# Attention kernel in slots: the product with the values and the side work moved one slot later relative to the scores

### What is the reference?

```python
# layer 0, per image (4 images, 128 channels, 4096 positions)
h = group_norm(x)                                  # 32 groups
q, k, v = h @ Wq + bq, h @ Wk + bk, h @ Wv + bv
attn = softmax(q @ k.T * C ** -0.5)                # 4096 x 4096
x = x + (attn @ v) @ Wo + bo
# layer 1, per token
t = tokens(x)
t = t + linear_window_attention(layernorm(t))      # no softmax; windows of 766 keys for 256 queries
p = softmax(layernorm(t) @ router_w + router_b)    # 8 experts, the best 2 kept, renormalised
t = t + sum over the 2 kept: p_e * (layernorm(t) @ expert_w[e] + expert_b[e])
```

### What was edited?

The product with the values, the projection of the values, the heads' copy, the residual load and all side work come one slot later relative to the scores; the queries are projected 6 slots ahead of their first scores in place of 7, which keeps their place in the side work. Apart from that, the gates are turned and stored in the side work's slot 15 in place of 14. The side's slot j thus falls on the scores' slot i with j = i + 4 (mod 16) in place of j = i + 5, so that the row totals, made in slots i = 3, 7, 11, 15, fall on j = 7, 11, 15, 3 in place of j = 8, 12, 0, 4.

```diff
     DELAY = 5
-    PV_START = 11
-    SIDE_START = 27
+    PV_START = 12
+    SIDE_START = 28
...
-    KEY_LEAD, QUERY_LEAD = 2, 7
-    VALUE_SLOT, STAT_SLOT, GROUP_SLOT, NORM_SLOT = 5, 1, 3, 5
+    KEY_LEAD, QUERY_LEAD = 2, 6
+    VALUE_SLOT, STAT_SLOT, GROUP_SLOT, NORM_SLOT = 6, 1, 3, 5
...
                     if j == 10:
                         exp_logits(n - 3)
-                    if j == 14:
+                    if j == 15:
                         store_gates(n - 3)
...
                     if j == 9:
                         router(n - 3)
-                    if j == 14:
+                    if j == 15:
                         turn_gates(n - 3)
```

### What does the profiler show before the change?

The page is one execution under the profiler, slowest core; times in us unless marked ns, Lnnn a source line. Parts: engine busy times, 40 slices in busy tenths (PEclk is TensorE's granted clock), DMA queues, the critical chain, the costliest instruction groups (busy, mean ns, idle before and its releaser), DMA issues.

```text
span 2160.3 us, 34936 instructions
## 1 busy us (share of the span) xinstructions
PE 2012.6 (93%) x11812; PEld 1281.8 (59%) x11903; DVE 1795.9 (83%) x3204; ACT 1600.7 (74%) x3122; POOL 682.2 (32%) x1704
## 2 busy tenths in 40 slices
PE   3889999999999999999999999999999999999876
PEld 1555566655666666665666666665566666666542
DVE  4888888897888888888888898888788888888834
ACT  3788877778777777788677888777787777788720
POOL 0122233332233333332233333333333333333332
PEclk9999999999999999999999999999999999999997
DMA  2698888776788878786678777787667877777810
GB/s 68 130 173 164 159 153 153 148 134 121 141 153 151 148 146 152 147 154 135 121 140 153 151 154 151 152 151 132 119 131 147 149 149 140 144 147 146 155 32 15
DMA packets 1083173, 297.47 MB, mean 138 GB/s; under 512 B 1068156, under 2 KB 1070684, under 8 KB 1082996
## 3 DMA queue, kind: packets, MB, share of 16 engines
q1 hardware_dynamic: 1080224, 293.94, 72.5%
q10 hardware_dynamic: 2772, 1.31, 0.2%
HBM read 18.35 MB, written 8.39 MB: 12 GB/s over the span
## 4 chain that ended last, share of the span: by engine, by line
PE 61%; DVE 18%; ACT 7%; DMA 6%; issue 6%; POOL 1%; SPq 0%; DVEq 0%; POOLq 0%; ACTq 0%
PE psS L958 18%; PE ps L1060 10%; DVE probs L706 7%; PE psO L976 7%; PE psO L978 7%; PE psO L977 7%; DMA turned_p<-split 6%; DVE split L716 5%; PE ps L1014 3%; ACT probs L461 2%; PE ps L1004 2%; PE ps L1056 2%; ACT split L472 2%; PE ps L997 1%; PE ps L1032 1%
## 5 line engine op out<-in xcount | busy, mean ns | idle before, releaser
L461 ACT ACTIVATE probs<-psS,nb,sc 128x1024 f32<-128x1024 f32 x512 | 614.8, 1201 | 235.8 <-DVE probs L706 234.2
L706 DVE TENSOR_SCALAR_CACHE_REDUCE probs<-psS,nsc 128x1024 bf16<-128x1024 f32 x512 | 655.0, 1279 | 146.2 <-PE psS L958 142.8
L716 DVE SCALAR_TENSOR_TENSOR split<-probs,weight,split 128x1024 f16<-128x1024 f32 x512 | 660.0, 1289 | 27.8 <-ACT split L472 21.7
L976 PE MATMUL psO<-turned_p,vh 128*128 128x256 f16 x2048 | 558.7, 273 | 34.3 <-DMA turned_p<-split 32.3
L472 ACT ACTIVATE split<-probs,weight 128x1024 f16<-128x1024 f32 x512 | 585.4, 1143 | 5.4 <-DMA turned_p<-split 2.0
L978 PE MATMUL psO<-turned_p,vl 128*128 128x256 f16 x2048 | 558.8, 273 | 0.0
L977 PE MATMUL psO<-turned_p,vh 128*128 128x256 f16 x2048 | 558.7, 273 | 0.0
L958 PE MATMUL psS<-kh,qh 128*128 128x512 f16 x1024 | 304.9, 379 | 10.4 <-ACT probs L461 7.9
L958 PE MATMUL psS<-kh,ql 128*128 128x512 f16 x1024 | 304.6, 379 | 0.0
L958 PE MATMUL psS<-kl,qh 128*128 128x512 f16 x1024 | 304.6, 379 | 0.0
L976 PEld LDWEIGHTS psO<-turned_p,vh 128*128 128x128 f16 x2048 | 200.8, 98 | 127.0 <-ACT zg L479 36.0
(11 more groups left out here) (175 smaller groups left out, 2433.2 us busy)
## 6 DMA issues: line engine op xcount, KB each, us to landing
h<-x_in SPq DMA_DIRECT2D x32, 256.0 KB, 3.9
turned_p<-split SPq DMA_TRANSPOSE x512, 4.3
tt<-x_in SPq DMA_DIRECT2D x32, 256.0 KB, 3.8
out<-ob SPq DMA_DIRECT2D x32, 256.0 KB, 3.3
ew_s<-expert_w ACTq DMA_DIRECT2D x1, 512.0 KB
wkv_s<-l_wkvT ACTq DMA_DIRECT2D x1, 128.0 KB
bkv_s<-l_bkv_rows ACTq DMA_DIRECT2D x1, 128.0 KB
turned_p<-c_sel ACTq DMA_DIRECT2D x1, 96.0 KB
```

The lines of the kernel that those rows point to most:

```text
L461: nc.scalar.activation(probs[:, k % RP, :], bank("scores", k), ACT.Exp, scale=sc[:, :], bias=nb[:, t % 2, g:g + 1], accum_out=rowsum[:, t ...
L706: v.tensor_scalar(probs[:, k % RP, 0:KG // 2].bitcast(bf16), bank("scores", k), nsc[:, :], None, ALU.mult, ALU.min, accum_out=nb[:, t % 2, ...
L716: v.scalar_tensor_tensor(split[:, k % RH, 1, :], probs[:, k % RP, :], weight[:, t % 2, g:g + 1], split[:, k % RH, 0, :], ALU.mult, ALU.sub ...
L976: mm(dst, vh[:, kt, :], high, start=(kt == 0), stop=False)
```

### What were the times without the change?

| what | before |
|---|---|
| median of 3 runs | 2163.72 us (2162.27 to 2164.16) |
| the profiled execution | 2162.18 us |
| its span | 2160.3 us |
| TensorE matmul (PE) busy | 2012.6 us, 93% |
| VectorE (DVE) busy | 1795.9 us, 83% |
| ScalarE (ACT) busy | 1600.7 us, 74% |
| GpSimd (POOL) busy | 682.2 us, 32% |
| mean granted TensorE clock | 0.991 |
| DMA queue with the turns | 72.5% of 16 engines |

### What was predicted before the run?

TensorE was taken to bound the kernel where the change acts, in slots that carry an expert. The sum was 2163.7 - 54 + 93 + 4 + 3 = 2210 us, given as 2206 for small regained waits; range 2170 to 2230 us.

### Did it help?

Change in run time: +3.0%.

The changed kernel took 2229.36 us (median of 4 runs, 2227.5 to 2229.48) against 2163.17 us before: the ratio is 1.0304, 95% interval 1.0286 to 1.0322. It is 66 us slower. The last scores of the profiled execution start at 2033.1 us before and 2095.9 us after, and from there to the end it is 127.2 and 131.6 us. So 62.8 us of the longer span lie in the steady part and 4.4 us in the drain.

What follows compares the result with a forecast made beforehand.

Steps and rivals of the forecast that it cites:

- The stall at the root, and its way to TensorE: Side slot 3: VectorE idles 4.1 us for the row total behind GpSimd's root; TensorE waits 2.9 us, 93 us in 32 chunks.
- The 4 us more for the first three chunks: First three chunks, without experts, are bound nearer to VectorE and may pay the full 4.1 us stall: 4 us more.
- The stall at the tie-breaking: Slot 11: the total falls behind the tie-breaking on GpSimd, a stall of about 1 us that TensorE's slack should take.
- The gain of 54 us from the two waits of TensorE: TensorE's waits for the turned block (32.3 us) and the gates (26.0 us): 54 us of the 58 gone.
- The drain: End of the kernel: grows by one slot less the slot saved at the front, about 3 us.

### Why was the prediction right in direction and near in time, and where its terms were wrong?

The forecast was 2206 us, slower by 43 us, within 2170 to 2230; measured 2229.36 us, slower by 66 us, at the range's upper edge. The main cause of the measured outcome is that GpSimd makes the row totals too late, which the prediction named, but priced in one of two places only: with the shift, the fourth row total of a chunk falls into the slot in which GpSimd has the layer norm root, and the second into that of the tie-breaking, and GpSimd works its program in order. VectorE's wait for the total rose from 25.4 to 129.7 us by it. With GpSimd's three small sums put ahead of that side work in both slots, and nothing else changed, the kernel took 2152.0 us in place of 2229.36 us, faster than before the change (2163.59 us beside it). A part of the loss, an estimate of about 12 us at most, came by way of TensorE's granted clock: 0.991 in the mean before, 0.986 after, and 0.990 with both mended. The forecast had no term for it, and it is inside the savings told below. Term by term:

- **The stall at the root, and its way to TensorE: right in mechanism, sized too large.** The prediction put it at 97 us (2.9 us in each of 32 chunks and 4 us more). Mending that slot alone gave 51.5 us (2177.82 us), and 57.8 us when slot 11 was mended already (2209.76 against 2152.0 us). The mis-sized term is the root's length. In the timeline of before that it was read from, the time from VectorE's seed for the root to GpSimd's total was 5.3 us (951.44 to 956.77); in the timeline of after it is 4.3 us (916.37 to 920.68). VectorE idles 3.15 us there in place of the 4.1 us forecast and TensorE 1.71 us in place of 2.9. The section on the hardware shows where that microsecond lay. The 4 us more for the first three chunks are not shown by any run by themselves.
- **The stall at the tie-breaking: seen, and held to be free; this is the step that failed.** The prediction said that about 1 us of VectorE's idleness there "TensorE's slack there should take". The stall was 1.07 us in the chunk shown, as forecast, but it did not end in slack: three slots later ScalarE's copy of the heads, for which TensorE must wait before it starts the next chunk's product with the values, came late. Mending that slot alone gave 19.6 us (2209.76 us in place of 2229.36), and the wait for the heads fell from 43.3 to 22.3 us; with the other slot mended already it gave 25.8 us.
- **The gain of 54 us from the two waits of TensorE that the shift was to remove, for the block turned by the DMA and for the gates: arrived in small part; the second failed step.** With both stalls mended, the kernel is only 11.6 us faster than the kernel before that ran beside it (2152.0 against 2163.59 us), its longer drain of about 2 us counted in (129.0 us from the last scores to the end, against 127.2 us). The product's wait for the turned block went, as forecast, but the same first product of a chunk must also wait for ScalarE's copy of the heads, which lay hidden behind the DMA wait of 32.3 us (2.0 us were listed) and shows as 22.3 us once that wait is gone; the weight load in front of that product waited for the heads as long before the change as after the mending, 36.0 and 36.1 us. The gates' wait could never give 26 us: about 15 us of it is in 4 waits of up to 6.7 us that stay in every kernel with the gates in slot 15, and moving the gates alone in the kernel before gave nothing (ratio 0.9994, 0.9984 to 1.0003), because the wait for the turned block, one slot later, rose from 32.3 to 45.7 us. With the shift it did give something: with the gates left a slot earlier the changed kernel took 2245.63 us in place of 2229.36. Another 18 us of TensorE's waiting appeared in small places: for the gated product (4.2 to 8.6 us at its spread, 1.8 to 9.3 us at the expert's matmul) and for the normalised tokens (6.1 to 12.4 us). No run took these apart.
- **The drain: 3 us forecast.** From the last scores to the end it grew by 4.4 us in the changed kernel and by 1.8 us with both stalls mended: right in size.

The forecast sum was 97 + 0 - 54 + 3 = 46 us; with the measured terms it is about 55 + 23 - 12 = 66 us (the means of the two values for each stall, and the gain with the drain in it). Two errors, 42 us too much loss at the root and 39 us too much gain, nearly cancelled, which is luck and no merit of the forecast; what was left was the stall held to be free. That the measured terms add up to 66 us is no proof of them, since they are differences of the same measured times.

### What carries over to other kernels?

When work moves by a slot against other work, write down for each engine which jobs now share a slot, and in what order its program has them: a short job on an idle engine that others need soon belongs ahead of a long one that none needs soon. Here, put there, the shift gained 11.6 us; left where it was, an engine that is busy 29% of the time costs 77 us.

A wait that is listed for an instruction is only the last one to end. Before its microseconds are booked as a gain, ask what else the same instruction, and the same engine a slot or two on, waits for: here 32 us of DMA wait covered 22 us of another, and 11 us of gate wait moved into the next slot.

A stall of 1 us per chunk can count though TensorE does not idle at that moment: here it came out at ScalarE's copy three slots on, and cost 20 to 26 us in 32 chunks.

### What did the runs show of the hardware that was not expected?

The same GpSimd instruction on 128x4 elements takes 0.20 or 1.2 us. In the kernel before, 952.5 to 954.5 us of the timeline:

```profile
952.65 0.20 POOL L302 TENSOR_TENSOR rsm<-rsm 128x4 f32<-128x4 f32 x1
...
952.77 1.28 DVE L716 SCALAR_TENSOR_TENSOR split<-probs,weight,split 128x1024 f16<-128x1024 f32 x1
...
952.93 1.18 POOL L304 TENSOR_TENSOR rsm<-rsm 128x4 f32<-128x4 f32 x1
...
954.19 0.20 POOL L306 TENSOR_TENSOR rsm<-rsm,halves 128x4 f32<-128x4 f32 x1
```

This is a step of the root. The long one starts 0.16 us into VectorE's split and ends at 954.11, 0.06 us after it; its neighbours take 0.20 us. The timeline of the kernel after has the same at another place: the weights (L337) start at 920.98, 0.19 us into the split, and take 1.21 us, to 922.19 against the split's end at 922.06, while their shortest is 0.27 us over the run. The root of that chunk has no long step, since VectorE, waiting for the total behind it, ran no split meanwhile: all twelve steps take 0.20 us there. So, as far as these two timelines show, the stall shortened its own cause by 1 us. The Trainium skill tells of this in "SBUF — State Buffer", "SBUF: two separate sides": the port pair that VectorE and GpSimd share is an exclusive lock, and of a VectorE instruction with two inputs in SBUF and a GpSimd instruction that reads SBUF, the one that starts first holds it for its whole length. The trace agrees as far as it goes: the split reads two tiles in SBUF, and the row minimum (L706), which reads PSUM, ran from 916.28 to 917.56 beside four root steps of 0.20 us. No run here varied VectorE's operands to prove it.
